# New instruction orders on the four compute engines of a decoder layer on eight cores

**Profiler page.** How to read it: one execution, slowest core, us unless ns; L and a number is a source line. 1 busy time by engine, 2 the same in 40 slices (tenths; PEclk the granted TensorE clock), 3 DMA queues, 4 the chain that set the end, 5 groups by cost and what they waited for, 6 DMA issues and landing times.

```text
span 182.4 us, 3978 instructions; the slowest of 8 cores (181.2 to 182.5 us)
## 1 busy us (share of the span) xinstructions
PE 165.5 (91%) x1365; PEld 134.4 (74%) x1365; DVE 134.2 (74%) x351; ACT 117.2 (64%) x302; POOL 99.5 (55%) x138
## 2 busy tenths in 40 slices
PE   7978989989979888889999999999895999999972
PEld 6768866758757657568769878788785788888862
DVE  0898977998799988979745577869799745557451
ACT  2756894867846645465787867585670667777680
POOL 1375764853784874004666843968240385554482
PEclk9999999999999999999999999999998799999998
DMA  4845568593049000000000000000001000000002
GB/s 123 197 131 136 141 160 226 149 221 133 22 110 266 10 7 0 5 0 0 2 5 0 0 4 2 0 0 4 0 0 57 2 0 4 0 0 2 0 4 59
DMA packets 10748, 9.95 MB, mean 55 GB/s; under 512 B 1808, under 2 KB 10320, under 8 KB 10320
## 3 DMA queue, kind: packets, MB, share of 16 engines
q1 hardware_dynamic: 10032, 9.20, 19.4%
q10 hardware_dynamic: 696, 0.49, 0.8%
HBM read 5.99 MB, written 0.52 MB: 36 GB/s over the span
## 4 chain that ended last, share of the span: by engine, by line
PE 60%; DVE 18%; issue 8%; POOL 6%; ACT 6%; DVEq 0%; ACTq 0%; POOLq 0%
PE pY L994 11%; PE pV L994 4%; PE pV L911 4%; PE pV L798 4%; DVE mx L667 3%; PE pH L981 3%; PE pS L868 3%; PE pT L897 3%; PE pX L791 3%; POOL xw L474 3%; PE pH L983 3%; PE pH L982 3%; PE pU L983 2%; PE pU L981 2%; PE pU L982 2%
## 5 line engine op out<-in xcount | busy, mean ns | idle before, releaser
L474 POOL TENSOR_TENSOR xw<-qr,xw 128x512 f32<-128x512 f32 x18 | 23.1, 1284 | 35.5 <-ACT qr L585 18.0
L994 PE MATMUL pY<-w_d,xn1T 128*128 128x128 f32 x216 | 28.9, 277 | 0.6 <-ACT kr L583 0.5
L994 PEld LDWEIGHTS pY<-w_d,xn1T 128*128 128x128 f32 x216 | 27.3, 192 | 2.8 <-issue 1.7
L771 DVE SCALAR_TENSOR_TENSOR th<-th,pH 128x512 f32<-128x512 f32 x27 | 18.5, 684 | 13.2 <-ACT th L567 12.9
L474 POOL TENSOR_TENSOR xw<-kr,xw 128x512 f32<-128x512 f32 x17 | 21.9, 1287 | 8.4 <-ACT kr L583 6.6
L667 DVE TENSOR_REDUCE mx<-pS 128x4 f32<-128x512 f32 x32 | 21.9, 684 | 4.2 <-PE pS L868 4.1
L527 ACT ACTIVATE PT<-pT 128x512 f32<-128x512 f32 x32 | 19.1, 597 | 8.6 <-PE pT L897 6.8
L583 ACT ACTIVATE qr<-pY,comb 128x128 f32<-128x128 f32 x64 | 18.3, 372 | 6.0 <-PE pY L994 5.9
L567 ACT ACTIVATE th<-pH 128x512 f32<-128x512 f32 x27 | 16.3, 604 | 8.3 <-PE pH L983 8.1
L777 DVE SCALAR_TENSOR_TENSOR xn1T<-th,pU 128x512 f32<-128x512 f32 x27 | 18.5, 686 | 1.3 <-PE pY L994 0.4
L897 PE MATMUL pT<-stacks 120*128 120x128 bf16 x128 | 15.1, 219 | 0.7 <-ACT PT L527 0.6
(11 more groups left out here) (183 smaller groups left out, 417.3 us busy)
## 6 DMA issues: line engine op xcount, KB each, us to landing
stacks<-split SPq DMA_DIRECT2D x24, 128.0 KB
gate_raw<-gate_dram SPq DMA_DIRECT2D x1, 1152.0 KB, 8.1
up_raw<-up_dram SPq DMA_DIRECT2D x1, 1152.0 KB, 9.1
w_d<-down_dram SPq DMA_DIRECT2D x1, 1152.0 KB, 7.6
xl<-x_dram SPq DMA_DIRECT2D x4, 128.0 KB, 5.0
ctxs<-ctxT_dram SPq DMA_DIRECT2D x1, 480.0 KB, 7.4
stacks<-bias_rows_dram SPq DMA_DIRECT2D x3, 128.0 KB
out_dram<-xw SPq DMA_DIRECT2D x1, 256.0 KB, 2.7
```

The source lines that it names most:

```text
L474: pool.tensor_tensor(so_far, yw[i % 2], so_far, ALU.add).then_inc(s.acc_ok, 1)
L771: dve.scalar_tensor_tensor(act_a[:, i % 2, :], th[:, i % 2, :], 1.0, H_BANK[SECOND[i]][:, :], ALU.add, ALU.mult).then_inc(s.a_ok, 1)
L994: last = pe.matmul(Y_BANK[SECOND[i]][:, q * SEQ:(q + 1) * SEQ], gb[:, i % 2, q * SEQ:(q + 1) * SEQ], w_d[:, e, :], start=True, stop=True)
```

**Starting point.**

- device time, median of 3: 185.01 us (184.55 to 185.33)
- profiled execution, span of the slowest core: 182.4 us (cores: 181.2 to 182.5)
- TensorE matmul (PE) busy: 165.5 us (91%), 1365 matmuls
- TensorE weight load (PEld): 134.4 us (74%)
- VectorE (DVE): 134.2 us (74%)
- ScalarE (ACT): 117.2 us (64%)
- GpSimd (POOL): 99.5 us (55%)
- chain that ended last, by engine: PE 60%, DVE 18%, issue 8%, POOL 6%, ACT 6%
- mean granted TensorE clock of the cores: 0.985 to 0.996

**Reference program.**

```python
# x: (64, 128, 128); ctx: (64, 120, 128); 16 heads of 8; D = 128
def attn(x):                                   # causal, rope over all of D, alibi
    q, k, v = rope(x @ wq.T), rope(x @ wk.T), x @ wv.T      # then split in heads
    s = einsum('bhqd,bhkd->bhqk', q, k) / sqrt(8) + slope[h] * (kpos - qpos)
    s = where(causal, -1e9, s)
    return (softmax(s) @ v) @ out_w.T + out_b
def xattn(x, ctx, lens):                       # one head
    s = where(qpos >= lens & kpos >= lens, -1e13, x @ ctx.T / sqrt(128))
    return (softmax(s) @ ctx) @ W.T + b
def ffn(x):                                    # 16 experts of 128, 2 shared experts
    scores = sigmoid(x @ router_w.T)
    # two best of 4 groups, four best experts of scores + bias; weights sum to 2.5
    comb = weights_of_the_picked(scores, bias)  # zero for the other experts
    y = einsum('etf,efd->etd', silu(x @ gate_w[e]) * (x @ up_w[e]), down_w)
    return sum_e(comb * y) + shared_experts(x)
x = x + attn(_layernorm(x))
x = x + xattn(_layernorm(x), ctx, lens)
x = x + ffn(_layernorm(x))
```

**Patch.** The four tables are replaced by others that hold the same steps: 274 on TensorE, 165 on VectorE, 197 on ScalarE, 107 on GpSimd, and in both versions KW steps with 62 matmuls in all. No step's code, tile, wait or transfer is changed, and the order of SyncE's transfers is the same. The tables were found by a search that replays measured durations and the times in which engines lock one another out. Of the tables, with lines left out:

```diff
 TENSOR_ORDER = steps("""
-    A1.0 KW.3 AK.0 AQ.0 KW.8 A1.1 KW.7 AK.1 AV.0 AQ.1 KW.3 A1.2 VW.0 AV.1 AQ.2 AK.2 A1.3 KW.7 S.0 VW.1 S.1 KW.5 S.2 AQ.3 S.3 AK.3 S.4 M.0 KW.4 S.5 T.0
-    AV.2 S.6 T.1 V.0 S.7 T.2 V.1 S.8 M.1 T.3 V.2 KW.2 S.9 V.3 T.4 KW.1 S.10 C1.0 T.5 S.11 KW.1 C2.0 V.4 T.6 M.2 S.12 C3.0 V.5 T.7 V.6 S.13 KW.2 V.7
...
-    T.14 V.13 C6.1 S.21 C1.2 T.15 S.22 C7.1 V.14 V.15 S.23 C2.2 KW.1 C1.3 M.4 KW.1 C3.2 KW.1 C2.3 KW.3 C3.3 S.24 KW.8 S.25 C4.2 KW.1 C4.3 M.5 C5.2
-    S.26 T.16 C5.3 C6.2 S.27 T.17 C7.2 C6.3 V.16 S.28 C7.3 T.18 V.17 AV.3 T.19 V.18 S.29 KW.1 V.19 L3.0 S.30 C1.4 M.6 T.20 R.0 T.21 E.0 S.31 C2.4 T.22
...
-    E.12 F.11 E.13 C4.6 C4.7 F.12 C5.6 C5.7 E.14 C6.6 F.13 C6.7 C7.6 C7.7 E.15 F.14 E.16 F.15 L3.1 E.17 R.1 F.16 E.18 E.19 F.17 E.20 F.18 F.19 E.21
-    E.22 F.20 F.21 E.23 E.24 F.22 F.23 E.25 E.26 F.24 F.25 E.27 E.28 F.26 F.27 E.29 F.28 E.30 E.31 F.29 E.32 F.30 F.31 E.33 E.34 F.32 F.33 E.35 F.34
-    F.35
+    KW.3 KW.8 KW.7 KW.3 A1.0 A1.1 AK.0 AQ.0 KW.7 AV.0 AK.1 A1.2 AQ.1 AV.1 AQ.2 KW.5 S.0 VW.0 S.1 AK.2 S.2 VW.1 S.3 A1.3 KW.4 S.4 AV.2 M.0 AQ.3 S.5
+    T.0 S.6 T.1 AK.3 S.7 V.0 T.2 KW.2 KW.1 S.8 V.1 M.1 T.3 S.9 V.2 T.4 S.10 V.3 T.5 KW.1 S.11 V.4 C1.0 T.6 V.5 S.12 M.2 C2.0 T.7 S.13 C3.0 KW.2 V.6
...
+    T.14 V.12 S.22 V.13 C7.0 C6.1 T.15 S.23 V.14 C1.2 V.15 C7.1 S.24 C2.2 M.4 C1.3 M.5 S.25 KW.1 KW.1 C3.2 C2.3 KW.1 KW.1 KW.3 C3.3 T.16 KW.8 T.17
+    V.16 S.26 C4.2 C4.3 T.18 C5.2 C5.3 S.27 C6.2 T.19 C6.3 C7.2 V.17 V.18 C7.3 S.28 V.19 C1.4 M.6 T.20 S.29 L3.0 S.30 V.20 T.21 R.0 E.0 V.21 T.22
...
+    C3.7 E.12 F.11 E.13 C4.6 C4.7 C5.6 F.12 C5.7 C6.6 E.14 F.13 C6.7 C7.6 E.15 F.14 C7.7 E.16 F.15 E.17 L3.1 R.1 F.16 E.18 E.19 F.17 E.20 F.18 F.19
+    E.21 F.20 E.22 E.23 E.24 F.21 F.22 E.25 F.23 E.26 E.27 F.24 F.25 E.28 F.26 E.29 F.27 F.28 E.30 E.31 E.32 F.29 F.30 E.33 F.31 E.34 F.32 F.33 E.35
+    F.34 F.35 KW.1 KW.1
 """)
...
 VECTOR_ORDER = steps("""
-    A0.0 FL.2 N1.0 FL.3 A0.1 FL.6 AK.0 AQ.0 N1.1 A3.0 A0.2 A0.3 A4.0 AK.1 N1.2 N1.3 AQ.1 A3.1 FL.7 FL.10 AQ.2 AK.2 S.0 A4.1 S.1 S.2 A3.2 S.3 S.4 M.0
...
-    S.29 S.30 C1.4 M.6 L3.0 K0.0 K1.0 E.0 K2.0 E.1 K3.0 E.2 C1.5 S.31 C3.4 E.3 C3.5 N2.4 M.7 E.4 N2.5 C5.4 E.5 E.6 E.7 C7.4 C5.5 E.8 N3.4 E.9 C7.5
-    E.10 C1.6 C1.7 N3.5 E.11 C3.6 C3.7 E.12 N2.6 N2.7 E.13 C5.6 C5.7 E.14 C7.6 C7.7 E.15 N3.6 N3.7 E.16 L3.1 E.17 K0.1 K1.1 E.18 K2.1 E.19 E.20 K3.1
+    A0.0 A0.1 N1.0 FL.2 N1.1 A0.2 A0.3 AK.0 AQ.0 A3.0 N1.2 FL.3 FL.6 A4.0 AQ.1 N1.3 AK.1 AQ.2 A3.1 S.0 S.1 A4.1 S.2 FL.7 S.3 AK.2 S.4 M.0 S.5 A3.2
...
+    M.6 S.29 S.30 L3.0 C1.4 K0.0 E.0 K1.0 K2.0 E.1 K3.0 E.2 S.31 C1.5 M.7 E.3 E.4 C3.4 C3.5 E.5 N2.4 N2.5 E.6 C5.4 E.7 C5.5 E.8 C7.4 E.9 C7.5 C1.6
+    E.10 C1.7 N3.4 N3.5 E.11 C3.6 C3.7 E.12 N2.6 N2.7 C5.6 E.13 C5.7 E.14 C7.6 E.15 C7.7 N3.6 E.16 N3.7 E.17 L3.1 K0.1 K1.1 K2.1 E.18 E.19 E.20 K3.1
     E.21 E.22 E.23 E.24 E.25 E.26 E.27 E.28 E.29 E.30 E.31 E.32 E.33 E.34 E.35 F.35
 """)
...
 SCALAR_ORDER = steps("""
-    FL.0 A1.0 FL.1 B3.0 A3.0 B4.0 A4.0 A1.1 FL.4 AV.0 B3.1 A1.2 A3.1 AV.1 VW.0 A4.1 B4.1 A1.3 FL.5 A3.2 FL.8 B3.2 FL.9 A4.2 M.0 B4.2 T.0 T.1 T.2 M.1
...
-    T.14 C6.1 T.15 U.3 W.3 C2.2 M.4 W.4 C2.3 MD.4 W.5 C4.2 C4.3 M.5 P2.2 T.16 C6.2 P2.3 T.17 C6.3 MD.5 T.18 T.19 U.4 L3.0 M.6 T.20 AV.3 R.0 MD.6 E.0
...
-    E.16 L3.1 E.17 F.15 R.1 E.18 F.16 E.19 F.17 E.20 E.21 F.18 E.22 F.19 F.20 F.21 E.23 E.24 F.22 F.23 E.25 E.26 F.24 F.25 E.27 E.28 F.26 F.27 E.29
...
+    FL.0 FL.1 A1.0 FL.4 A1.1 B3.0 A3.0 AV.0 B4.0 A4.0 A1.2 FL.5 FL.8 B3.1 A3.1 A3.2 B4.1 VW.0 AV.1 FL.9 A1.3 A4.1 M.0 B3.2 A4.2 T.0 T.1 VW.1 A3.3
...
+    C6.0 T.14 C6.1 T.15 AV.3 U.3 M.4 W.3 MD.4 M.5 C2.2 C2.3 W.4 T.16 T.17 C4.2 C4.3 T.18 P2.2 P2.3 C6.2 C6.3 MD.5 T.19 U.4 W.5 M.6 T.20 MD.6 L3.0 R.0
...
+    F.14 E.16 F.15 E.17 L3.1 R.1 E.18 E.19 F.16 F.17 E.20 F.18 E.21 E.22 F.19 F.20 E.23 E.24 F.21 F.22 E.25 E.26 F.23 F.24 E.27 E.28 F.25 F.26 E.29
...
 """)
...
 POOL_ORDER = steps("""
-    A0.0 A0.1 MS.0 A3.0 A0.2 A4.0 XK.0 A0.3 A3.1 MK.0 MK.1 MK.2 A4.1 A3.2 MK.3 M.0 MK.4 XB.0 XB.1 M.1 MK.5 MK.6 MK.7 A4.2 XB.2 M.2 W.0 XW.0 N2.0 A3.3
-    M.3 N2.1 C6.0 W.1 W.2 XW.1 A4.3 C6.1 N3.0 M.4 N3.1 XW.2 N2.2 N2.3 M.5 XW.3 W.3 C6.2 C6.3 N3.2 N3.3 M.6 W.4 W.5 F.0 M.7 N2.4 N2.5 F.1 F.2 F.3 F.4
...
+    A0.0 A0.1 A0.2 MS.0 A0.3 A3.0 A4.0 MK.0 MK.1 A3.1 XK.0 M.0 A3.2 XB.0 A4.1 A4.2 M.1 M.2 XB.1 MK.2 XB.2 A3.3 MK.3 N2.0 M.3 A4.3 XW.0 W.0 N2.1 W.1
+    W.2 C6.0 XW.1 C6.1 MK.4 M.4 M.5 N3.0 N3.1 W.3 N2.2 N2.3 XW.2 XW.3 W.4 C6.2 C6.3 M.6 N3.2 N3.3 W.5 M.7 F.0 F.1 F.2 F.3 N2.4 N2.5 MK.5 F.4 F.5 XW.4
...
 """)
```

More of the change, by code:

```diff
@@ L76 @@
 TENSOR_ORDER = steps("""
-    A1.0 KW.3 AK.0 AQ.0 KW.8 A1.1 KW.7 AK.1 AV.0 AQ.1 KW.3 A1.2 VW.0 AV.1 AQ.2 AK.2 A1.3 KW.7 S.0 VW.1 S.1 KW.5 S.2 AQ.3 S.3 AK.3 S.4 M.0 KW.4 S.5 T.0
-    AV.2 S.6 T.1 V.0 S.7 T.2 V.1 S.8 M.1 T.3 V.2 KW.2 S.9 V.3 T.4 KW.1 S.10 C1.0 T.5 S.11 KW.1 C2.0 V.4 T.6 M.2 S.12 C3.0 V.5 T.7 V.6 S.13 KW.2 V.7
-    KW.2 S.14 T.8 C1.1 S.15 C4.0 T.9 C2.1 V.8 C5.0 S.16 T.10 C3.1 V.9 M.3 S.17 T.11 C6.0 V.10 KW.1 S.18 T.12 V.11 C7.0 S.19 C4.1 T.13 C5.1 S.20 V.12
-    T.14 V.13 C6.1 S.21 C1.2 T.15 S.22 C7.1 V.14 V.15 S.23 C2.2 KW.1 C1.3 M.4 KW.1 C3.2 KW.1 C2.3 KW.3 C3.3 S.24 KW.8 S.25 C4.2 KW.1 C4.3 M.5 C5.2
@@ L81 @@
-    S.26 T.16 C5.3 C6.2 S.27 T.17 C7.2 C6.3 V.16 S.28 C7.3 T.18 V.17 AV.3 T.19 V.18 S.29 KW.1 V.19 L3.0 S.30 C1.4 M.6 T.20 R.0 T.21 E.0 S.31 C2.4 T.22
-    V.20 V.21 V.22 T.23 E.1 T.24 F.0 T.25 V.23 E.2 C3.4 C1.5 F.1 T.26 E.3 C2.5 F.2 M.7 C3.5 E.4 V.24 V.25 C4.4 F.3 C5.4 E.5 T.27 F.4 T.28 V.26 E.6
-    V.27 C4.5 F.5 C6.4 T.29 E.7 F.6 C7.4 T.30 C5.5 E.8 F.7 C6.5 V.28 C1.6 E.9 F.8 C7.5 V.29 T.31 E.10 V.30 V.31 F.9 C1.7 E.11 C2.6 C2.7 F.10 C3.6 C3.7
-    E.12 F.11 E.13 C4.6 C4.7 F.12 C5.6 C5.7 E.14 C6.6 F.13 C6.7 C7.6 C7.7 E.15 F.14 E.16 F.15 L3.1 E.17 R.1 F.16 E.18 E.19 F.17 E.20 F.18 F.19 E.21
@@ L85 @@
-    E.22 F.20 F.21 E.23 E.24 F.22 F.23 E.25 E.26 F.24 F.25 E.27 E.28 F.26 F.27 E.29 F.28 E.30 E.31 F.29 E.32 F.30 F.31 E.33 E.34 F.32 F.33 E.35 F.34
-    F.35
+    KW.3 KW.8 KW.7 KW.3 A1.0 A1.1 AK.0 AQ.0 KW.7 AV.0 AK.1 A1.2 AQ.1 AV.1 AQ.2 KW.5 S.0 VW.0 S.1 AK.2 S.2 VW.1 S.3 A1.3 KW.4 S.4 AV.2 M.0 AQ.3 S.5
+    T.0 S.6 T.1 AK.3 S.7 V.0 T.2 KW.2 KW.1 S.8 V.1 M.1 T.3 S.9 V.2 T.4 S.10 V.3 T.5 KW.1 S.11 V.4 C1.0 T.6 V.5 S.12 M.2 C2.0 T.7 S.13 C3.0 KW.2 V.6
+    V.7 KW.2 S.14 T.8 C1.1 S.15 T.9 S.16 V.8 T.10 C2.1 S.17 C4.0 C3.1 V.9 V.10 M.3 S.18 T.11 C5.0 AV.3 S.19 T.12 C4.1 V.11 S.20 T.13 C5.1 S.21 C6.0
@@ new lines @@
+    T.14 V.12 S.22 V.13 C7.0 C6.1 T.15 S.23 V.14 C1.2 V.15 C7.1 S.24 C2.2 M.4 C1.3 M.5 S.25 KW.1 KW.1 C3.2 C2.3 KW.1 KW.1 KW.3 C3.3 T.16 KW.8 T.17
+    V.16 S.26 C4.2 C4.3 T.18 C5.2 C5.3 S.27 C6.2 T.19 C6.3 C7.2 V.17 V.18 C7.3 S.28 V.19 C1.4 M.6 T.20 S.29 L3.0 S.30 V.20 T.21 R.0 E.0 V.21 T.22
+    T.23 C2.4 F.0 V.22 T.24 E.1 V.23 E.2 T.25 S.31 F.1 C3.4 C1.5 T.26 E.3 M.7 F.2 C2.5 V.24 V.25 E.4 F.3 T.27 C3.5 E.5 F.4 V.26 E.6 V.27 C4.4 T.28
+    F.5 E.7 C4.5 T.29 C5.4 F.6 V.28 V.29 C6.4 T.30 C5.5 E.8 F.7 C6.5 T.31 C7.4 E.9 C1.6 F.8 V.30 C7.5 E.10 V.31 F.9 C2.6 C1.7 E.11 C2.7 F.10 C3.6
@@ L91 @@
-    S.5 A4.2 S.6 S.7 AQ.3 S.8 M.1 S.9 FL.11 S.10 C1.0 S.11 AK.3 S.12 C3.0 S.13 M.2 S.14 N2.0 C1.1 S.15 A3.3 C5.0 S.16 C3.1 S.17 M.3 N2.1 S.18 S.19
-    A4.3 C5.1 S.20 C7.0 S.21 C1.2 S.22 C7.1 N3.0 S.23 C1.3 M.4 N3.1 C3.2 C3.3 S.24 N2.2 N2.3 S.25 C5.2 S.26 C5.3 M.5 S.27 C7.2 C7.3 S.28 N3.2 N3.3
-    S.29 S.30 C1.4 M.6 L3.0 K0.0 K1.0 E.0 K2.0 E.1 K3.0 E.2 C1.5 S.31 C3.4 E.3 C3.5 N2.4 M.7 E.4 N2.5 C5.4 E.5 E.6 E.7 C7.4 C5.5 E.8 N3.4 E.9 C7.5
-    E.10 C1.6 C1.7 N3.5 E.11 C3.6 C3.7 E.12 N2.6 N2.7 E.13 C5.6 C5.7 E.14 C7.6 C7.7 E.15 N3.6 N3.7 E.16 L3.1 E.17 K0.1 K1.1 E.18 K2.1 E.19 E.20 K3.1
+    A0.0 A0.1 N1.0 FL.2 N1.1 A0.2 A0.3 AK.0 AQ.0 A3.0 N1.2 FL.3 FL.6 A4.0 AQ.1 N1.3 AK.1 AQ.2 A3.1 S.0 S.1 A4.1 S.2 FL.7 S.3 AK.2 S.4 M.0 S.5 A3.2
@@ new lines @@
+    S.6 AQ.3 S.7 FL.10 S.8 A4.2 M.1 S.9 FL.11 S.10 AK.3 S.11 C1.0 S.12 M.2 S.13 C3.0 S.14 A3.3 S.15 C1.1 S.16 N2.0 S.17 C3.1 S.18 M.3 C5.0 N2.1 S.19
+    A4.3 S.20 C5.1 S.21 S.22 C7.0 S.23 C1.2 C7.1 S.24 M.4 N3.0 N3.1 C1.3 C3.2 C3.3 M.5 S.25 N2.2 N2.3 S.26 C5.2 C5.3 S.27 C7.2 C7.3 S.28 N3.2 N3.3
+    M.6 S.29 S.30 L3.0 C1.4 K0.0 E.0 K1.0 K2.0 E.1 K3.0 E.2 S.31 C1.5 M.7 E.3 E.4 C3.4 C3.5 E.5 N2.4 N2.5 E.6 C5.4 E.7 C5.5 E.8 C7.4 E.9 C7.5 C1.6
+    E.10 C1.7 N3.4 N3.5 E.11 C3.6 C3.7 E.12 N2.6 N2.7 C5.6 E.13 C5.7 E.14 C7.6 E.15 C7.7 N3.6 E.16 N3.7 E.17 L3.1 K0.1 K1.1 K2.1 E.18 E.19 E.20 K3.1
@@ L98 @@
 SCALAR_ORDER = steps("""
-    FL.0 A1.0 FL.1 B3.0 A3.0 B4.0 A4.0 A1.1 FL.4 AV.0 B3.1 A1.2 A3.1 AV.1 VW.0 A4.1 B4.1 A1.3 FL.5 A3.2 FL.8 B3.2 FL.9 A4.2 M.0 B4.2 T.0 T.1 T.2 M.1
-    AV.2 T.3 VW.1 U.0 T.4 A3.3 W.0 T.5 C2.0 W.1 T.6 M.2 B3.3 T.7 U.1 T.8 C4.0 T.9 C2.1 W.2 T.10 P2.0 A4.3 M.3 T.11 C6.0 B4.3 T.12 U.2 C4.1 T.13 P2.1
-    T.14 C6.1 T.15 U.3 W.3 C2.2 M.4 W.4 C2.3 MD.4 W.5 C4.2 C4.3 M.5 P2.2 T.16 C6.2 P2.3 T.17 C6.3 MD.5 T.18 T.19 U.4 L3.0 M.6 T.20 AV.3 R.0 MD.6 E.0
-    T.21 T.22 E.1 T.23 T.24 C2.4 T.25 U.5 E.2 F.0 F.1 E.3 C2.5 M.7 F.2 E.4 MD.7 C4.4 T.26 F.3 E.5 T.27 P2.4 F.4 E.6 T.28 F.5 E.7 C6.4 C4.5 T.29 U.6
@@ L103 @@
```

(16 more changed lines are left out.)

**Estimate beforehand.** TensorE, its matmuls busy 91% of the span, was taken to bound the kernel. Gains of 0.3 + 1.0 + 0.3 = 1.6 us, cut to 1.2 for later waits, gave 183.8 us, range 181.9 to 185.9 us.

**Outcome.** New time over old: 1.0515, so slower.

The kernel with the new tables takes 194.63 us (192.76 to 195.39, 4 runs) against 184.88 us for the kernel before on the same chip: a ratio of 1.0515, with a 95% interval of 1.0462 to 1.0567. It is 9.7 us slower. I had forecast 183.8 us. In some executions of any of these kernels the time is some per cent longer while cores show a lower granted clock, and all medians, ratios and intervals here leave those executions out.

The account below looks back on a forecast made before the run.

Parts of the forecast that it names:

- The first scores should come up to 1 us sooner: At the head: despite a later first projection, fewer fillers and mask copies behind it bring S.0 earlier; net gain 0.3 us.
- The rival that I named: Delayed start moves first stacks back 1 us, TensorE idles before F.19, clock halves twice: 186.2 us; slower by over 0.5%: 0.17.
- The normalisation before the first L3 should give back about 1 us: Before the first routing: all but one GpSimd subtraction moved earlier, the last waiting for a ScalarE copy; about 1 us gained.
- At the second routing I count nothing: Second routing: K2.1 ahead of E.18 on VectorE only divides TensorE's 1.84 us idle time otherwise; counted as no gain.
- The 0.3 us counted for the two fillers put behind the last product: At the first routing's end of the sum: two filler matmuls moved behind the last product, gain 0.3 us.

**Why the prediction was wrong.**

**The main cause.** The new tables make the first experts start 8 to 12 us later (80.1 to 84.4 instead of 71.6 to 72.2 us), and only about 2 us of it are regained behind, at the second routing. Kernels with the old order up to some step and the new order behind it give each stretch its share: with the old order up to S.7 the kernel took 1.0216 of the time before instead of 1.0515, with the old order up to S.23 1.0091, up to the first expert 0.9981. In us of 184.9 that is 5.5 for the steps of the first 31 us, 2.3 from S.7 to S.23, 2.0 from S.23 to the first expert, and a gain of 0.4 behind it, 9.5 in all (by the intervals the first share is uncertain by about 1 us, the others by about 0.6). Of the 5.5 us, about 3.4 go back to TensorE's clock, which fell to half while TensorE waited for the late transfers of the first scores.

**"The first scores should come up to 1 us sooner": this step failed.** The delay of the first projection, A1.0, to 9.1 us came out (9.12), though by two slips: eight fillers in 1.30 us make 3.4 us of 21 and not the 3.1 that I wrote, and measured they took 3.3. Nor are the fillers the whole delay. VectorE now does A0.1 ahead of N1.0, so that the second of A1.0's operands was normalised by 8.08 us, against 7.36 before: without any filler A1.0 would have been some 0.7 us late. I did not look at that. But the path from there to S.0 is no TensorE work that fewer fillers could shorten. It runs through the rope steps, the splits and six transfers on SyncE, and the last transfer's issue to S.0 took 4.8 us before and 5.0 after. The delay went through whole: on the slowest core the last issue comes at 18.47 instead of 16.78 us and S.0 at 23.49 instead of 21.59 (22.2 to 23.6 on the eight cores, before 21.1 to 21.7), 1.9 us later where I had promised up to 1 us sooner. I had counted TensorE's queue, saw no wait ahead of S.0 in the trace of before, and took S.0 for free; it had just been covered by seven fillers and a transpose.

**The rival that I named happened, at several times its price.** I wrote that TensorE would idle as before F.19, fall to half clock at the first scores, and that the time would be 186.2 us. TensorE idled 3.54 us before S.0, and seven of eight cores came out of that wait at 1.2 GHz, the slowest until 29.4 us. With 24 more fillers in that wait and nothing else changed, the kernel took 1.0331 of the time before instead of 1.0515. So about 3.4 us go back to the half clock, uncertain by 1.3, and about 2 us are left of the head for the late transfers and the rest of its order. The drop costs more here than at the second routing, because the next steps of each engine hang on S.0 to S.3. In the new tables TensorE does the transpose A1.3 only behind S.3, and ScalarE's A4.1, which feeds the second quarter's transfers and stood ahead of A1.3 before, stands behind it: A4.1 comes at 30.7 instead of 20.1 us, the second quarter's last transfer is issued at 33.9 instead of 25.2 us (31.1 with the fillers), the third quarter's at 43.2 instead of 35.7, and TensorE waits again, 3.1 us before S.16. Six of eight cores then run at half clock once more near 50 to 57 us, the second drop of my rival. What A4.1's place costs by itself is read from the traces and not isolated. The price of 186.2 us had the drops in it, but not this chain, and nothing of the stretch behind S.7. The Trainium skill, "TensorE: Matmul & The Clock Gate", Part 1, describes these two levels, with the lower one as that of an idle engine. The traces agree: from 24 to 30 us the granted clock of the slowest core is 0.55, behind the wait, and at the second routing of the kernel before, a matmul of 0.39 us takes 0.63 behind a wait of 1.84.

**The stretch between S.7 and the first expert was missing from my sum.** I took it as full and therefore neutral. It costs 4.3 us. With the old order up to S.7 and the new one behind it, S.16 is only 0.5 us later than before (both on core 0), but C1.0 3.1 us, C7.0 8.3 us and, as its bank comes free only with C7.0's result, C1.2 5.4 us: the new order runs the scores ahead and the chain of output projection and cross-attention (C1 to C7) behind, and that chain ends in L3.0, the transpose ahead of the first router. Behind S.23, ScalarE's copy for C2.2 stands behind a weight copy, a transfer's issue and a copy that itself waits, and TensorE goes from C2.2 to C3.2 in 3.2 us instead of 1.4. That the order in these stretches costs this is shown by the kernels above; that these two places make it is read from traces and not isolated, and some of it is again the clock, which falls to half ahead of the first expert on four to six of the eight cores of these kernels.

**"The normalisation before the first L3 should give back about 1 us": right at its place, by a narrow margin, and worth nothing.** It takes 0.35 instead of 1.95 us, and from C7.3 to L3.0 it is 2.8 instead of 4.4 us. The last subtraction does wait for a later copy of ScalarE, but it still starts beside this normalisation, 0.11 us behind it on every core. And C7.3 itself is 9.5 us or more late. The stretching has moved on: with the old order up to S.7 and the new one behind it,

```profile
45.93 1.97 DVE L615 TENSOR_SCALAR xn<-x,mv,rstd 128x128 f32<-128x128 f32 x1
...
46.01 1.80 POOL L450 TENSOR_TENSOR gate_l<-gate_raw,gate_h 128x768 fp32r<-128x768 f32 x1
47.95 0.48 PE L791 MATMUL pX<-q_sb,xn 128*128 128x128 f32 x1 [1.44 <-DVE xn L615]
```

a normalisation of 0.34 us again takes 1.97, and TensorE waits 1.44 us for it, 21 us earlier than it did before. With GpSimd's subtractions cut to a sixth, the old order gained 3.0 us (0.9836 of before, 181.65 us) and the order new behind S.7 3.3 (1.0038 of before instead of 1.0216), so the collision costs about 3 us in either and explains, with the uncertainty of the four times, at most 1 us of the difference. The Trainium skill, "SBUF — State Buffer", section "Who interferes with whom", says that the two engines hold a shared port pair exclusively and that the one which issues later waits wholly. The traces agree that a stretched VectorE instruction ends with GpSimd's, and that the order of the two decides: a normalisation that starts 0.10 us or more ahead of the subtraction takes 0.33 to 0.35 us, and at the first L3 of the new kernel the subtraction takes 1.91 instead of 1.80, though VectorE's instruction still ran 0.24 us beside it. But by the recorded starts VectorE loses narrow races as well, 0.07 to 0.09 us ahead in both places shown as long (rows 67.01 and 67.08 before, 45.93 and 46.01 here).

**"At the second routing I count nothing": wrong by 2 us at its place.** With K2.1 ahead of E.18, VectorE's small steps no longer meet GpSimd's addition (0.17 instead of 0.93 us for one of them), F.19 follows without a wait, and from E.18 to F.20 it is 9.65 us on the slowest core instead of 11.8 to 13.4. But 1.3 to 1.7 us are lost between E.0 and L3.1, and with the old order up to E.0 and the new one behind it the kernel takes 0.9981 of the time before (0.9961 to 1.0001). The 0.3 us counted for the two fillers put behind the last product show in no run by themselves; they are part of that 0.2%.

**What to carry to other kernels.**

When steps are reordered, price the head not by the queue of the busiest engine but by the chain that brings the first operands, from the last issue to the first use: a step without a recorded wait may stand just behind its transfer, covered by fillers. Ask of every new wait whether TensorE's clock may fall in it (here it fell on seven cores in waits of 2.5 to 3.5 us, and one core kept it through 2.9), and put the fillers there rather than before the first useful step. A plan that removes two visible stalls can still lose to one that keeps them: follow the chain that ends in the next stage (here C1.0 to L3.0) and see when each of its steps comes, and not only where an engine idles.

**What the runs showed that I had not expected.**

- The same program came out differently on the eight cores: behind the wait before S.0 one core kept its clock, four ran 3.4 us at half and three 6.8 us, and the spans went from 188.2 to 192.4 us, where before they went from 181.2 to 182.5. With fillers in that wait they went from 187.0 to 189.1: the waits made the kernel slower and also less even.
- Cutting GpSimd's six subtractions to a sixth gained 3.0 us of 184.7, although GpSimd is busy for only 55% of the span and the chain of before does not name these instructions: their cost shows as long VectorE instructions.
- The two parts at S.7 add up: 3.25% for the new order up to S.7 alone and 2.16% for the new order behind it alone make 5.4%, against 5.15% for both.
